# The drain of a batch pipeline written out per engine, with six banks and a new step order

### Which function is being tuned?

```python
x = x + attn_ref(cond_ref(x, cond, W1, b1, W2, b2), Wq, bq, Wk, bk, Wv, bv, Wo, bo)   # 16 heads of 16, rope
x = x + ffn_ref(cond2_ref(x, cond, W_f, b_f, W_i, b_i, W_h, b_h), gate_w, gate_proj_w, up_proj_w, down_proj_w)

# cond2_ref
f = sigmoid(x @ W_f.T + b_f); i = sigmoid(x @ W_i.T + b_i); s = f + i + EPS
new_info = i / s * (x @ W_h.T + b_h)
lc = cumsum(log(f / s + EPS), axis=1)
scaling = exp(lc[:, -1:] - padded(lc)[:, :-1])
hidden = cumsum(scaling * new_info, axis=1) + exp(lc) * initial_hidden[:, None]

# ffn_ref, over all 8192 tokens
probs = softmax(x @ gate_w); topk_w, topk_idx = top_k(probs, 2); topk_w /= sum(topk_w)
out = sum over e of combine[:, e:e + 1] * (silu(x @ gate_proj_w[e]) * (x @ up_proj_w[e]) @ down_proj_w[e])
```

### Which lines change?

Stages of several operations move by one (`pv2`, `exp6`, `ov2`, `i`, `a_i`, `aex`, `hm`, `hs`, `dec`, `ms13`, `ms14`, the row stores and others), and the order of the operations in a step is a new one on SyncE, GpSimd, ScalarE, VectorE and TensorE, with a new order of `JOBS`. The last four steps are no longer run as steps: each compute engine has a `drain()` that lists its remaining operations in an order of its own. In it 17 jobs of TensorE use six banks in turn (the two of `ps_sm` and the four of `ps_st`) in place of the two of `ps_job`. The splits of the weights stand between the operations of `drain()`, and `up_low(0)` moves from behind the tables to before the last logits are taken. The arithmetic is the same. Left out of the diff below are the new orders of the steps on SyncE, GpSimd and ScalarE, and the places where `bank[...]` became `bank_of(...)`.

```diff
@@ -56,15 +56,15 @@
 
 STAGE_NAMES = [
     "ld_x y",
-    "st_k ld_k0 st_q k q sk1 sk2 sq1 sq2 a_k a_q ck0 ck1 cq0 cq1 g_k g_q",
-    "ld_q ld_k1 v ms0 ms1 ms2 ms3 ms4 ms5 ms6 ms7 ms8 ms9 ms10 ms11 ms12 ms13 ms14 vlin rm0 rm1 rm2 rm3 rm4 "
-    "rm5 rm6 rm7 rm8 rm9 rm10 rm11 rm12 rm13 rm14",
-    "ld_mx ms15 mt st0 st1 st2 pv0 st3 st4 st5 st6 pv1 st7 pv2 rm15 mxs mxr exp0 exp1 exp2 ov0 exp3 exp4 exp5 "
-    "ov1 exp6 ov2 g_v",
-    "ld_res pv3 tr0 tr1 aro wo i norm0 norm1 resid exp7 ov3 a_at a_i g_o",
-    "st_x1 f h x1 gsum gsum1 gsum2 info cum hm hs a_f ln a_x1 dec gates",
-    "lg hid hf lgc top a_hid aex",
-    "rank ranks places scat"]
+    "k q sk1 sq1 sk2 sq2 a_k a_q ck0 cq0 ck1 cq1 g_k g_q",
+    "st_k st_q ld_k0 ld_q ld_k1 v ms0 ms1 ms2 ms3 ms4 ms5 ms6 ms7 ms8 ms9 ms10 ms11 ms12 vlin rm0 rm1 rm2 rm3 "
+    "rm4 rm5 rm6 rm7 rm8 rm9 rm10 rm11 g_v",
+    "ld_mx ms13 ms14 ms15 mt st0 st1 st2 pv0 st3 st4 st5 st6 pv1 st7 rm12 rm13 rm14 rm15 mxs mxr exp0 exp1 "
+    "exp2 ov0 exp3 exp4 exp5 ov1",
+    "ld_res pv2 pv3 tr0 tr1 aro wo norm0 norm1 resid exp6 ov2 exp7 ov3 a_at g_o",
+    "i f h x1 gsum gsum1 gsum2 info cum a_i a_f ln a_x1 gates",
+    "st_x1 hid lg hm hs hf lgc top dec a_hid",
...
+
+
+JOBS = ["pv2", "i", "f", "k", "mt", None, "v", "q", "pv3", "rank", "tr0", "tr1", "h", "pv0", "hid", "lg",
+        "aro", "x1", "pv1", "wo"]
 
 
 class Batch:
...
@@ -337,9 +339,33 @@
         for n in range(2):
             evacuated[f"tr{n}"] = (v_tr, n + 1)
 
+        late_banks = [x[:].rearrange("p a t -> p (a t)") for x in ps_sm] + [
+            ps_st[u][:, n].rearrange("p a t -> p (a t)") for u in range(2) for n in range(2)]
+        late_jobs = [(job.split(":")[0], NB - 1 - int(job.split(":")[1])) for job in (
+            "h:1 x1:1 lg:2 hid:2 aro:0 wo:0 rank:2 i:0 f:0 lg:1 hid:1 x1:0 h:0 rank:1 lg:0 hid:0 rank:0").split()]
+
+        def late(name, b):
+            return b.i is None and (name, b.offset) in late_jobs
+
+        def bank_of(name, b):
+            if late(name, b):
+                return late_banks[late_jobs.index((name, b.offset)) % len(late_banks)]
+            return bank[name]
+
+        def late_free(name, b):
+            n = late_jobs.index((name, b.offset)) - len(late_banks)
+            if n < 0:
+                last = Batch(None, NB - 1)
+                return [(v_max.sem, v_max.of(last, NH))] if n + len(late_banks) < 2 else [(a_exp.sem, a_exp.of(last, 8))]
+            job, before = late_jobs[n][0], Batch(None, late_jobs[n][1])
+            got = evacuated[job]
+            return [(got[0].sem, got[0].of(before, got[1]))]
+
         def bank_free(step, job):
 
 
+            if late(job, step.batch(job)):
+                return late_free(job, step.batch(job))
             at = JOBS.index(job)
             for n in range(at - 2, at - 2 * len(JOBS), -2):
                 name = JOBS[n % len(JOBS)]
@@ -351,7 +377,10 @@
                     return [(got[0].sem, got[0].of(batch, got[1]))]
             return []
 
-        def all_steps(eng, body, counts=()):
+        def last(n):
+            return Batch(None, NB - 1 - n)
+
+        def all_steps(eng, body, counts=(), until=STEPS):
 
             for t in range(LOOP_FROM):
                 body(Step(None, t))
@@ -362,7 +391,7 @@
                     body(Step(i, LOOP_FROM + t))
             for count, _ in counts:
                 count.leave(N_IN_LOOP)
-            for t in range(LOOP_TO, STEPS):
+            for t in range(LOOP_TO, until):
                 body(Step(None, t))
 
 
...
             pool.wait_ge(setup_done, SETUP_DONE)
-            all_steps(pool, step, [(steps, 4 * UNROLL * 3)])
+            all_steps(pool, step, [(steps, 4 * UNROLL * 3)], DRAIN)
+
+            def drain():
+                normal_gates(last(1))
+                rope_outputs(last(0))
+                scatter(last(3))
+                scatter(last(2))
+                normal_gates(last(0))
+                scatter(last(1))
+                scatter(last(0))
+
+            drain()
+
 
...
 
             act.wait_ge(setup_done, SETUP_DONE)
-            all_steps(act, step)
+            all_steps(act, step, until=DRAIN)
+
+            def drain():
+                decays(last(2))
+                exp(last(0), 6)
+                outputs(last(0), 2)
+                shares(last(3))
+                admit(last(1))
+                forget(last(1))
+                exp(last(0), 7)
+                gate_high(0)
+                outputs(last(0), 3)
+                gate_high(1)
+                gate_high(2)
+                residual_rows(last(1))
+                retention(last(1))
+                hidden_rows(last(2))
+                gate_high(3)
+                turned_outputs(last(0))
+                decays(last(1))
+                shares(last(2))
+                up_high(0)
+                admit(last(0))
+                forget(last(0))
+                hidden_rows(last(1))
+                residual_rows(last(0))
+                up_high(1)
+                shares(last(1))
+                retention(last(0))
+                up_high(2)
+                decays(last(0))
+                up_high(3)
+                shares(last(0))
+                hidden_rows(last(0))
+
+            drain()
 
             act.wait_ge(ends_ready, 1)
             for e in range(PAD_HALF, NE):
...
@@ -1186,53 +1249,91 @@
 
             def step(s):
                 n = s.batch
-                add_decayed(n("hf"))
+                row_max(n("rm12"), 12)
+                row_max(n("rm13"), 13)
+                scaled_info(n("hm"))
+                cumulate_info(n("hs"))
+                row_max(n("rm14"), 14)
                 row_max(n("rm15"), 15)
                 split_maxima(n("mxs"))
+                add_decayed(n("hf"))
                 gate_sum(n("gsum"))
+                max_rows(n("mxr"))
+                reciprocal(n("gsum1"), 0)
+                reciprocal(n("gsum2"), 1)
                 take_values(n("vlin"))
-                reciprocal(n("gsum1"), 0)
-                max_rows(n("mxr"))
                 row_max(n("rm0"), 0)
                 row_max(n("rm1"), 1)
-                reciprocal(n("gsum2"), 1)
-                if s.i is None and s.offset == NB - 1 + 5:
-                    gate_low(3)
                 row_max(n("rm2"), 2)
-                normalise(n("norm0"), 0)
-                normalise(n("norm1"), 1)
-                first_rest(n("sk1"), k_rope, k_split, k_rest, a_k0, v_k1)
+                take_ranks(n("ranks"))
                 row_max(n("rm3"), 3)
                 row_max(n("rm4"), 4)
-                take_ranks(n("ranks"))
-                if s.i is None and s.offset == NB - 1 + 4:
-                    gate_low(0)
-                    gate_low(1)
+                normalise(n("norm0"), 0)
+                row_max(n("rm5"), 5)
+                normalise(n("norm1"), 1)
+                row_max(n("rm6"), 6)
+                first_rest(n("sk1"), k_rope, k_split, k_rest, a_k0, v_k1)
                 new_info(n("info"))
-                row_max(n("rm5"), 5)
-                row_max(n("rm6"), 6)
-                take_logits(n("lgc"))
+                row_max(n("rm7"), 7)
+                row_max(n("rm8"), 8)
+                first_rest(n("sq1"), q_rope, q_split, q_rest, a_q0, v_q1)
                 places(n("places"))
                 last_rest(n("sk2"), k_rest, k_split, a_k1, v_k)
-                row_max(n("rm7"), 7)
-                first_rest(n("sq1"), q_rope, q_split, q_rest, a_q0, v_q1)
-                row_max(n("rm8"), 8)
+                take_logits(n("lgc"))
                 row_max(n("rm9"), 9)
-                cumulate(n("cum"))
-                if s.i is None and s.offset == NB - 1 + 4:
-                    gate_low(2)
                 last_rest(n("sq2"), q_rest, q_split, a_q1, v_q)
                 row_max(n("rm10"), 10)
+                cumulate(n("cum"))
+                top_two(n("top"))
+                row_max(n("rm11"), 11)
                 residual(n("resid"))
-                row_max(n("rm11"), 11)
-                row_max(n("rm12"), 12)
-                top_two(n("top"))
-                scaled_info(n("hm"))
-                cumulate_info(n("hs"))
-                row_max(n("rm13"), 13)
-                row_max(n("rm14"), 14)
-
-            all_steps(v, step, [(steps, V_STEPS * UNROLL)])
+
+            all_steps(v, step, [(steps, V_STEPS * UNROLL)], DRAIN)
+
+            def drain():
+                scaled_info(last(2))
+                cumulate_info(last(2))
+                add_decayed(last(2))
+                gate_sum(last(1))
+                reciprocal(last(1), 0)
+                reciprocal(last(1), 1)
+                take_ranks(last(3))
+                gate_low(0)
+                normalise(last(0), 0)
+                normalise(last(0), 1)
+                gate_low(1)
+                new_info(last(1))
+                places(last(3))
+                take_logits(last(2))
+                cumulate(last(1))
+                gate_low(2)
 ```

(152 more changed lines are left out.)

66 lines of the change are left out of this document (15 added, 51 removed).

### Where does the old version spend its time?

How to read it: one execution, slowest core, us unless ns; L and a number is a source line. 1 busy time by engine, 2 the same in 40 slices (tenths; PEclk the granted TensorE clock), 3 DMA queues, 4 the chain that set the end, 5 groups by cost and what they waited for, 6 DMA issues and landing times. The chain is left out here.

```text
span 1803.7 us, 38867 instructions
## 1 busy us (share of the span) xinstructions
PE 1631.1 (90%) x10530; PEld 1254.8 (70%) x10531; DVE 1404.6 (78%) x2915; ACT 1167.4 (65%) x1947; POOL 931.5 (52%) x844
## 2 busy tenths in 40 slices
PE   4788899899999999999998856999999999999997
PEld 3356676666767666666666544888888888888886
DVE  3568889999999999999999676666666666667665
ACT  2358687877777777778786863555555555555554
POOL 4265676767676767676776443333233333333233
PEclk9699999999999999999999867999999999999999
DMA  4455645363535454545454324333333333333332
GB/s 160 98 127 146 149 107 139 100 145 98 147 94 149 99 147 100 142 105 138 109 136 101 143 101 117 55 53 54 53 52 54 54 54 53 53 53 54 51 54 33
DMA packets 144483, 174.80 MB, mean 97 GB/s; under 512 B 18096, under 2 KB 128944, under 8 KB 139440
## 3 DMA queue, kind: packets, MB, share of 16 engines
q1 hardware_dynamic: 118128, 137.94, 30.6%
q0 software_dynamic: 25728, 35.67, 11.7%
q10 hardware_dynamic: 576, 0.56, 0.1%
HBM read 102.98 MB, written 70.59 MB: 96 GB/s over the span
## 5 line engine op out<-in xcount | busy, mean ns | idle before, releaser
L704 POOL DMA_INDIRECT out_rows<-ysb,xb x136 | 212.1, 1559 | 493.8 <-DVE ysb L1295 455.7
L995 DVE TENSOR_REDUCE mx<-ps_sm 128x2 f32<-128x512 f32 x512 | 330.8, 677 | 35.4 <-PE ps_sm L1415 34.4
L934 ACT CAST wd_parts<-wd_all 128x1024 fp32r x136 | 142.8, 1050 | 289.8 <-PE ps_job L1590 289.6
L965 DVE TENSOR_TENSOR wd_parts<-wd_all,wd_parts 128x1024 fp32r<-128x1024 f32 x136 | 166.7, 1226 | 204.1 <-ACT wd_parts L934 203.7
L744 ACT ACTIVATE att_mem<-ps_st 128x1024 f32<-128x1024 f32 x256 | 262.6, 1039 | 71.0 <-PE ps_st L1396 70.2
L1415 PE MATMUL ps_sm<-scores_mem 96*128 96x256 bf16 x1024 | 183.7, 281 | 37.0 <-DMA scores_mem<-q_parts 18.4
L1551 PE MATMUL ps_st<-wg_high,xb_T 128*128 x544 | 205.9, 419 | 10.3 <-issue 7.9
L599 POOL TENSOR_TENSOR mid_mem<-stage_mem 128x512 f32<-128x512 f32 x64 | 81.2, 1268 | 240.2 <-ACT stage_mem L731 236.1
L1576 PE MATMUL ps_st<-wu_high,xb_T 128*128 x544 | 203.8, 415 | 0.0
L1350 PE MATMUL ps_job<-mid_mem 128*128 128x256 f32 x768 | 190.0, 391 | 2.1 <-DVE mid_mem L1150 1.0
L675 POOL DMA_INDIRECT sorted_rows<-hrow,slots x128 | 130.5, 1019 | 73.2 <-issue 42.1
(11 more groups left out here) (163 smaller groups left out, 3726.1 us busy)
## 6 DMA issues: line engine op xcount, KB each, us to landing
scores_mem<-k_parts SPq DMA_DIRECT2D x384, 64.0 KB, 3.6
xb<-sorted_rows SPq DMA_DIRECT2D x136, 136.0 KB, 2.1
k_parts<-stage_mem SPq DMA_DIRECT2D x32, 384.0 KB, 2.8
q_parts<-stage_mem SPq DMA_DIRECT2D x32, 384.0 KB, 3.2
scores_mem<-q_parts SPq DMA_DIRECT2D x32, 384.0 KB, 4.5
stage_mem<-in_xT SPq DMA_DIRECT2D x32, 256.0 KB, 5.0
scores_mem<-q_parts SPq DMA_DIRECT2D x32, 256.0 KB, 5.4
mid_mem<-in_xT SPq DMA_DIRECT2D x32, 256.0 KB, 5.0
```

The costliest lines, as they stand in the source:

```text
L704: pool.indirect_dma_start(out=out, out_offset=bass.IndirectOffsetOnAxis(ap=xb[:, n.par, ROW_ID:ROW_ID + 1].bitcast(U32), axis=0), in_=ysb[ ...
L934: act.copy(wd_parts[:, :, 0], wd_all[:, bass.ds(column, 2 * FF)].rearrange("p (k d) -> p k d", k=4)).then_inc(f_wh.sem, 1)
L965: return v.tensor_tensor(o, a, b, op)
L995: v.tensor_reduce(mx[:, :, h], ps_sm[h % 2][:], AX.X, ALU.max).then_inc(v_max.sem, 1)
```

### How fast was the old version?

| what | value |
| --- | --- |
| median of 3 runs | 1802.68 us (1800.39 to 1804.48) |
| profiled execution | 1805.61 us, its span 1803.7 us |
| TensorE busy | 1631.1 us, 90% of the span |
| VectorE busy | 1404.6 us, 78% |
| ScalarE busy | 1167.4 us, 65% |
| GpSimd busy | 931.5 us, 52% |
| mean granted TensorE clock | 0.969 |
| first expert block's first matmul (L1551) | starts at 1101.39 us |

### What happened to the run time?

New time over old: 0.9861, so faster.

The changed kernel takes 1777.95 us (median of 4 runs, 1774.88 to 1780.05) beside 1803.26 us for the kernel before (1800.39 to 1804.48). The ratio is 0.9861, 95% interval 0.9841 to 0.9880: about 25 us, 1.4%, faster.

A forecast was written before the change was run, and what follows sets the result against it. It took TensorE and VectorE, nearly full, to bound the steady steps, and the last batch's dependency chain the drain. Gains of 10.3 us in the drain and 1.4 us in the steps gave 1791 us, range 1779 to 1805.

The forecast's parts named there:

- the term for the steady order: In the steady steps: the new order saves 0.05 us per step over some 28 steps, 1.4 us, of little weight.
- The drain's term: In the drain: three delays taken out of the last batch's chain (5.3, about 2 and about 3 us) save 10.3 us.
- the 1.8 us per step: In the steady steps: a new order can win at most TensorE's idle 1.8 us per step, and may lose as much.
- The scatters: In the drain: without the earlier batch's four scatters ahead, half of the 10.66 us of eight issues goes, 5.3 us.
- The table load for the last decays: In the drain: six banks and the own order bring this load, behind copies waiting for banks, about 3 us forward.
- The split beside GpSimd: In the drain: moving one of two 3.3 us VectorE splits away from beside GpSimd's work returns about 2 us.
- The rival of the prediction: Steady steps: VectorE waits for the output projection before its row maxima, 16.8 us in all, about 1809 us; slower had chance 0.14.

### Why was the prediction right in direction and wrong in size?

**Main cause.** The kernel became 25 us faster, and most of it came from the new stages and the new order of the steps, and not from the written-out drain. With the new stages and step order alone, and the old drain, the kernel took 1790.05 us, a ratio of 0.9905 to the kernel before on the same chip (1807.06 us there), 17 us less. With the written-out drain alone it took 1801.24 us, a ratio of 0.9977 to the same 1807.06 us, 4 us less by the ratio. Both together give 0.9861, so by the ratios the drain is worth 8 us on top of the new order (0.9905 less 0.9861, each uncertain by 0.002 either way). The steady step went from 30.39 to 29.79 us, in each of three kernels with the new order, and stayed at 30.43 with the old order and the new drain.

**Where in the kernel the order won.** The steady steps aren't the whole of it. VectorE's twelfth copy of the turned maxima, which comes once per step, stood at 402.1 to 406.3 us in three kernels with the old order and at 385.0 to 388.8 us in three with the new one, 17 us apart on average. Eleven steps at 0.60 us make 6.6 us, so the filling of the pipeline gave about 10 us of its own; no run takes that apart. The 18 steps behind it gave 10.9 us (546.88 to 536.02 us). With the old drain some 8 us of this were lost again: from the last batch's last attention output to the first expert matmul 74.9 us passed, where it was 67.3 before and is 64.4 with the written-out drain. That the order alone is worth 17 us in all, and 28 steps at 0.60 us make 17 too, is chance.

**The step that failed: the term for the steady order.** The prediction counted 0.05 us per step over 28 steps, 1.4 us, and called it an estimate of little weight. It was 0.60 us per step, 17 us over 28 steps, and the filling came on top. The drain's term missed the other way, 10.3 us forecast and 2.9 come of it (67.3 to 64.4 us, as above), so the forecast of 11.7 us is nearer to the 25 than its terms were. The prediction also bounded the gain by the 1.8 us per step in which TensorE stood idle. The gain stayed within that bound, but it didn't come out of the idle time, which grew: 455.92 - 426.38 = 29.5 us in 15 steps before, 446.81 - 415.49 = 31.3 us after. The two stretches, before and after (busy us of PE, PEld, DVE, ACT, POOL):

```profile
436.64:892.56 455.92, 426.38 (x3272) 313.51 (x3270) 421.13 (x901) 359.96 (x586) 330.52 (x331) 1.00 0.49 122
```

```profile
414.82:861.63 446.81, 415.49 (x3270) 314.80 (x3270) 431.11 (x901) 360.06 (x586) 349.56 (x331) 1.00 0.45 125
```

What fell is TensorE's busy time for the same matmuls, 28.4 to 27.7 us per step. The matmuls themselves didn't get shorter: their durations, which overlap, add up to 72.2 us per step in both. So they follow each other more closely, and stops too short to show as idle had counted as busy. The time from each matmul's start to the next one's, put down to the later of the two (mean of these 15 steps), tells where:

| TensorE's work in one step | before, us | after, us |
| --- | --- | --- |
| scores for the row maxima | 5.28 | 4.42 |
| the two turns of the attention outputs | 1.61 | 0.88 |
| the three other turns (hidden state, roped outputs, residual) | 1.89 | 1.44 |
| attention outputs | 4.47 | 4.20 |
| values, behind the turned maxima | 1.73 | 3.31 |
| all the rest | 15.41 | 15.54 |

The stops ahead of the first four rows gave back 2.3 us, and a new one took 1.6: the values now wait for VectorE to read out the turned maxima, 1.5 us in each step. Of the 0.7 us of busy time the row maxima's scores account for 0.44. The waits of TensorE's weight loads for the row maxima fell with them, before and after (us in total over 300 us, times, longest):

```profile
PEld ps_sm L1415 <- DVE mx L995: 14.3, 32, 0.7
```

```profile
PEld ps_sm L1515 <- DVE mx L1058: 7.2, 20, 0.4
```

**What shortens the step, as far as it is known.** Not VectorE's free time. In the old order, moving VectorE's taking of the values behind a reciprocal took its wait for them out and left the step at 30.42 us; letting all 16 row maxima read half as much even gave 30.91 us, with 5.25 us still in the first row of the table, while the same cut in the new order gave 29.56. So the stops there are not the reading itself. In the old order GpSimd ran the gates of the recurrence behind the rope of the keys and of the queries (in one step it worked from 615.89 to 626.90 us without a listed wait, having waited 5.7 us before), and VectorE's `new_info`, the recurrence's input, waited 1.0 us for them each step, with TensorE 0.5 us behind it; with cheaper maxima these waits grew to 1.8 and 1.0 us. In the new order GpSimd makes the gates ahead of the rope of the queries, and both waits are gone. Putting that one pair back in the changed kernel cost 217 us (ratio 1.1068 against 0.9861). So the new order needs the gates where they are. It is not shown that their place accounts for the 0.60 us: no run brought the old order to 29.8 us. Giving the first attention output a bank that doesn't wait for `new_info` would have tested it, but brought a longer wait on another bank, 33.9 us per step. What sets the old step is left open.

**The scatters: right in kind, 3.8 us and not 5.3.** The prediction had the last batch's scatters freed of the four issued ahead of them, and took half of the time of all eight. But the last batch's slots were ready only at 1083.60, 2.2 us behind the first of the eight. From its slots to its last scatter's issue 8.5 us passed before (1083.60 to 1092.05) and 4.7 us after (1051.66 to 1056.32). Of these 3.8 us, 2.0 are the queue ahead: the first of its four began 2.9 us behind the slots and now 0.8 us. The other 1.8 us the prediction didn't have. Its third scatter took 2.71 us on GpSimd beside VectorE's split behind the tables (from 1088.62), where each takes 0.97 us now, as the last one is issued at 1056.32 and the split begins at 1056.85. In the kernel before:

```profile
1087.76 0.97 POOL L675 DMA_INDIRECT sorted_rows<-hrow,slots  x1 [0.30 <-issue]
...
1089.03 2.71 POOL L675 DMA_INDIRECT sorted_rows<-hrow,slots  x1 [0.30 <-issue]
```

**The table load for the last decays: right, 2.7 us of 3.** From the start of the last `new_info` to that load 4.69 us passed before (1066.92 to 1071.61) and 2.03 us after (1038.74 to 1040.77). The two copies of ScalarE that stood between (at 1069.15 and 1071.00) come elsewhere now. Whether the six banks or the own order moved them, no run separates.

**The split beside GpSimd: right by itself, and given back.** GpSimd's rope of the last outputs took 5.7 us (1011.79 to 1017.53) in place of 7.7 us (1039.35 to 1047.09), the predicted 2 us. But the splits now stand on the chain of the last batch in new places: one split of VectorE ahead of the normalisation (at 1007.10) and two ahead of the residual (at 1018.74 and 1022.01). From the last batch's last attention output to its `new_info` 33.51 us passed, 0.65 more than the 32.86 of before. The Trainium skill, "SBUF — State Buffer", section "SBUF: two separate sides", says that VectorE and GpSimd share a pair of ports as an exclusive lock, held for the whole instruction, when the operation of VectorE has two inputs in SBUF, as a split has. The trace agrees: 3.26 us beside a split of 2.28 us, and 1.27 us without.

**What the sum left out: the last transfer.** The prediction summed 10.3 us in the drain. 6.9 us came up to the last scatter, and 4.0 us went back behind it, because the scatter was issued at 1056.32 and the last 1 MB of the down weights at 1056.62: it landed in 7.82 us. Before, it took 3.95 us, with the weights issued 3.3 us ahead of it. With those weights loaded behind the first blocks it landed in 3.50 us and the expert half began 4.2 us sooner behind it, but the first down projection then waited for them, and the expert half took 4.6 us more. So the give-back is the transfer of these weights, and putting it behind the first blocks only moves it. An earlier place, ahead of the rows of padding (issued from 1052.72), was not tried.

**The rival of the prediction, 0.6 us more per step, did not come.** The new order has VectorE take the residual last in its step, and no wait of VectorE for the output projection shows: its listed waits were for scores, 0.3 us at most each, and 0.2 us for an operation of its own. TensorE did get a new wait, of 1.5 us, but for the turned maxima, and the step is shorter all the same.

### What carries over to other kernels?

In a pipeline of many steps, price a new step order before a new drain: here 0.6 us a step and a shorter filling were more than a whole drain rewritten. Don't read the gain off the idle total, since short stops hide in busy time; compare the times from start to start. A place to look at is the engine that works without a gap ahead of an engine that waits each step (here GpSimd ahead of `new_info`), even where its own share of a step is only 73%. One swap in its order cost 217 us in the new order; that its place explains the gain over the old one is not shown. In a drain, ask what the earlier end will meet: here the scatter met the last weights.

### What did the runs show of the hardware?

TensorE's waits cost more than their length once the granted clock gives way. With GpSimd's gates put back behind the rope of the queries in the changed kernel, its waits grew from 2.1 us a step to 5.6 (three groups of waits, 33.0 + 7.3 + 4.1 us in 300 us, which are 7.9 steps of 38.1 us), and the step grew by 8.3 us, as TensorE's busy time grew from 27.7 to 32.5 us for the same matmuls: the granted clock over 500 to 800 us was 0.85, between the levels of 1.2 and 2.4 GHz, where it was 1.00 (2.4 GHz throughout) before the swap. The clock went back and forth there, as two stretches behind each other show (0.50 is 1.2 GHz):

```profile
477.10:504.40 27.30, 22.71 (x167) 16.78 (x164) 24.44 (x50) 18.03 (x30) 15.80 (x16) 1.00 0.41 101
504.40:514.60 10.20, 9.51 (x53) 7.27 (x54) 4.99 (x11) 6.40 (x10) 7.05 (x8) 0.50 0.29 93
```

With the logits moved to the other bank in the old order it was 0.91 and the step 3.5 us longer. At 1.9 to 2.1 us of idle time per step, in pieces of up to 1.5 us, the clock stayed at 1.00 in both orders. The Trainium skill, "TensorE: Matmul & The Clock Gate", section "HAM oscillation — how this bites in real kernels", describes a kernel whose clock falls and rises again in each round because TensorE pauses in it; the two stretches agree.

The last scatter landed about when a load issued beside it did, and not by its own size. In the changed kernel the last 1 MB of weights was issued at 1056.62 and took 7.3 us, to 1063.9; the last scatter, issued at 1056.32, landed at 1064.1. Before, the weights were issued at 1088.78 and took 6.3 us, to 1095.1; the last scatter, issued at 1092.05, landed at 1096.0. In the two kernels with one half of the change each, the weights were issued 0.1 and 0.3 us behind the scatter, and it took 8.52 and 7.50 us. With the weights issued later it landed after 3.50 us.

GpSimd's issue of a scatter is stretched by VectorE's splits as its products are: 2.71 us beside a split, 0.97 us without.
